# Attention scores from rows stacked by DMA instead of replicated projections

## The chip, the cores and the metric

The kernel runs on one core of a Trainium2 chip. The metric is the device time of that core in microseconds (us); a run's time is the median of several executions. The engines are called PE (TensorE), DVE (VectorE), ACT (ScalarE), POOL (GpSimd) and SP (SyncE, which here only issues DMAs).

## The reference

One transformer layer with a modulation by `c`: attention with 16 heads of 8 channels over 8 sequences of 256 tokens, and a mixture of 8 experts (top 2) with a shared one.

```python
mod = (silu(c) @ wmod)                       # sa, ca, ga, sb, cb, gb for each sequence
h = layernorm(x) * (1 + ca) + sa             # x is 8 x 256 x 128
q, k, v = h @ w_q.T, h @ w_k.T, h @ w_v.T    # 16 heads of 8
weights = softmax(einsum('bqhd,bkhd->bhqk', q, k) * 8 ** -0.5)
x = x + ga * (concat_heads(weights @ v) @ w_o.T)
h = layernorm(x) * (1 + cb) + sb
scores = softmax(h @ gate_w.T); cw = top-2 weights of scores + gate_b
routed = sum_e cw_e * (swiglu((h @ w1_e.T + b1) * (h @ w3_e.T + b3)) @ w2_e.T + b2_e)
return x + gb * (routed + shared expert)
```

## The kernel before

There are two parts. The **attention part** works on one sequence (256 tokens, two tiles of 128) per stage; the **FFN part** works on chunks of 512 tokens with nine experts each. Nothing of the FFN part's matmuls or elementwise work is touched, only where its operands lie.

The attention part is a software pipeline. A *body* `b` (from -2 to 7) has 16 *slots*, one for each head, and in it three sequences are at work: sequence `b + 2` is normalised and projected, the query scores of `b + 1` are made and their maxima taken, and `b` gets its key scores, exponentials and the product with V. Each engine has its own program with the same body, and tables such as `QK_AT` say in which slot a step stands; semaphores join them. Each engine runs its steps strictly in that order, and so does the queue of SP.

The products must be more exact than one pass of float32r allows, so that each operand is split into a high part (rounded to float32r) and a low part (the rest). `product` (lines 1060 to 1064) issues three matmuls: high x high, low x high, high x low. For the scores the three terms are put into the contraction. Each head has 8 channels, and 32 partitions of an operand hold for one head: high, low and high (or high, high and low) of its 8 channels and two rows for the maximum and two of -1, so that one matmul gives the score less the row's maximum.

To get these 32 rows for each head, the weights themselves are replicated: `wrep` has each head's 8 columns three times and 8 of zero. `qk_step` (1084) makes 24 matmuls of 256 columns a body, in slots 5, 8, 11 and 14, one group of four heads at a time. `hi_part` (515, ACT) rounds each of the four PSUM banks, `stacked` (746, DVE) subtracts it and leaves the mix of high and low in `stage`, and `copy_group` (418, POOL) copies the queries to `Qst` and writes the keys four times into `Kx`, each time with all but one head's 32 rows at zero. So every score matmul contracts over the full 128 partitions: `scores_q` (1108) one of 512 columns (two heads' keys) into a bank, `scores_k` (1121) two of 256.

The maxima of the query scores (`maximum`, 756, DVE) are transposed by PE (`maximaT`, 1151), split on ACT and DVE (`maxima_hi`, `maxima_lo`), and put into rows of `Qst` by four small DMAs on SP for each half of the heads (`maxima_rows`, 359). The key scores of heads 0 to 7 and 8 to 15 wait for their half's four DMAs (`mrow`).

`attend` (1135) is the product with V: 128x32 tiles of the array, four heads beside each other, in slots 5, 9 and 13 and in slot 0 of the next body. `normalise` (485) is on ACT, `h_lo` on DVE. In the last body `root2` (554) on ACT takes the square roots for the second normalisation, which changes ACT's table twice.

Bodies 2 to 5 are a loop of two bodies that runs twice; the others are written out.

Of the kernel before, what the change touches and what calls it, by code (L numbers as in the profile page):

```python
# [25 lines left out]
def block_kernel(nc, x_d, w4_d, cT_d, wmod_d, w13_d, w2_d, b13_d, b2_d, sb2_d, gw_d, gb_d, ident_d, cols_d, rev_d, y_d):  # L26
    fp32, f32r = mybir.dt.float32, mybir.dt.float32r
    ALU, ACT, AX = mybir.AluOpType, mybir.ActivationFunctionType, mybir.AxisListType
    P = 128
# [23 lines left out]
    XNT_AT, H_AT, HL_AT = 2, 3, 3  # L53
# [3 lines left out]
    MAXT1_AT, PARTS1_AT = 0, 1  # L57
    MAXT0_AT, PARTS0_AT = 9, 11
    OT_AT, DIV_AT = (5, 7), (4, 8)
    CT_AT, CHI_AT, CLO_AT = 13, 13, 13  # L60
    QK1_AT, STACK1_AT = (2, 4, 6, 8), (2, 4, 6, 8)
    XNT1_AT, H1_AT, HL1_AT = 0, 0, 0
    STD_AT, RSTD_AT = 2, 4
    GUARD_AT, GAB_AT, GA_AT, GA_OUT_AT = 2, 9, 12, 14
    MHI0_AT, MHI1_AT = 9, 0

    X2T_AT, GATE_AT = (4, 6, 7), (8, 9, 11)
    ROOT_AT, H2_AT, GEXP_AT = 1, (4, 6, 8), 12
    VAR_AT, XN2_AT, H2L_AT = 1, (2, 3, 4), (6, 7, 8)
# [7 lines left out]
    OUT_AT, RES_AT, ST2_AT = 15, 15, 1  # L77
    DMA = 16

    cwd = nc.dram_tensor("cw_scratch", (NE, NT * P), fp32, kind="Internal").ap()  # L80

    ctx = ExitStack()
    with ctx:
# [11 lines left out]
        wrep = [sb(f"wrep{n}", [P, 2, H, 4, HD], f32r) for n in range(2)]  # L95
# [17 lines left out]
        shift1 = sb("shift1", [P, NT])  # L113
        ident = sb("ident", [P, P])
        cols = sb("cols", [P, 3 + J])
        rev = sb("rev", [P, NE])
        zcol = sb("zcol", [P, 1])
# [4 lines left out]
        hiS = [sb(f"hiS{n}", [P, 2, S], f32r) for n in range(2)]  # L122
        stage = sb("stage", [P, 2, G, S], f32r)
        Qst = [sb(f"Qst{n}", [P, G, S], f32r) for n in range(2)]
        Kx = sb("Kx", [P, 2, H, S], f32r)
# [3 lines left out]
        mhl = sb("mhl", [8, 2, 2, S], f32r)  # L129
# [28 lines left out]
        H2h = Kx[:, 0, 0:H // 2, :].rearrange("p a b -> p (a b)")  # L158
        H2l = Kx[:, 0, H // 2:H, :].rearrange("p a b -> p (a b)")
# [3 lines left out]
        cwT = stage[:].bitcast(fp32).rearrange("p a g s -> p (a g s)")  # L163
        xn2 = [hiS[n][:].bitcast(fp32).rearrange("p a b -> p (a b)") for n in range(2)]
# [32 lines left out]
        wrep_done = sem("wrep_done")  # L197
# [24 lines left out]
        stage_ready = sem("stage_ready")  # L222
        copied = sem("copied")
# [3 lines left out]
        m_split = sem("m_split")  # L227
        mrow = [sem(f"mrow{n}") for n in range(2)]
# [68 lines left out]
        def bodies(e, body):  # L297

            for b in range(-2, 2):
                body(b, b % 2)  # L300
            with e.Fori(0, (NB - 4) // 2) as i:
                body(2 * i + 2, 0)
                body(2 * i + 3, 1)
# [1111 lines left out]
```

## Time and profile before

| | us |
|---|---|
| median of 3 runs (362.5 to 363.11) | 362.74 |
| span of the profiled execution, first to last instruction | 365.1 |
| attention, body 0 to 7, about | 41.4 to 199 |
| FFN, about | 199 to 365 |

| engine | busy us (share) |
|---|---|
| PE | 324.1 (89%) |
| PE weight loads | 238.8 (65%) |
| DVE | 289.1 (79%) |
| ACT | 224.5 (62%) |
| POOL | 191.0 (52%) |

Busy shares are averages over both parts. The page also has the span in 40 slices, with the share of TensorE's clock that was granted in tenths (PEclk), the DMA queues, and the chain of work that ended last: PE 72%, DVE 11%, ACT 6%, DMA 3%. A timeline row names start, length, engine, line and operation, and in brackets the idle time ahead of it and who ended that. Matmuls are pipelined, so that their lengths overlap; what one costs in a stream is the distance from one start to the next.

### The profile page before, as it was taken

What the parts mean: (1) busy time and instruction counts of PE and PEld (TensorE: products, weight loads), DVE (VectorE), ACT (ScalarE), POOL (GpSimd) and SP (SyncE); (2) the same over time, 40 slices, a digit from 0 to 9 for tenths busy, and PEclk for the clock granted to TensorE, in tenths of its full rate; (3) what the DMA queues carried; (4) which work ended last, traced back from release to release, by engine and by line L of the source; (5) the groups of instructions that cost most, each with busy time, mean ns of one, the idle gap of its engine ahead of it and who ended that gap; (6) DMA issues with size and microseconds to landing.
All of it is one profiled execution on the core that took longest, in us unless ns stands there. A gap on an engine that the chain in (4) does not pass through costs nothing.

```text
span 365.1 us, 6669 instructions
## 1 busy us (share of the span) xinstructions
PE 324.1 (89%) x1948; PEld 238.8 (65%) x1948; DVE 289.1 (79%) x577; ACT 224.5 (62%) x413; POOL 191.0 (52%) x256
## 2 busy tenths in 40 slices
PE   2368898999999999999599998869999999999974
PEld 2355666777777786867387675646777777776741
DVE  2779767788888888887642689997899999998982
ACT  1444678787878778777794457562645545464441
POOL 2079927474645555578000044744557577666770
PEclk9978999999999999999885899996999999999995
DMA  6800000000000000000000051102112311121210
GB/s 194 322 7 0 4 3 4 4 2 5 4 2 4 2 2 2 1 4 3 4 0 0 7 115 53 55 17 79 35 57 86 85 52 64 59 85 57 77 38 30
DMA packets 8071, 14.81 MB, mean 41 GB/s; under 512 B 2008, under 2 KB 2400, under 8 KB 7920
## 3 DMA queue, kind: packets, MB, share of 16 engines
q1 hardware_dynamic: 8032, 14.51, 12.5%
q8 instruction: 11, 0.18, 0.2%
q14 instruction: 12, 0.10, 0.1%
q10 hardware_dynamic: 16, 0.02, 0.0%
HBM read 13.15 MB, written 1.11 MB: 39 GB/s over the span
## 4 chain that ended last, share of the span: by engine, by line
PE 72%; DVE 11%; ACT 6%; issue 5%; DMA 3%; POOL 1%; POOLq 1%; DVEq 0%; SPq 0%; ACTq 0%
PE bank L1062 12%; PE bank L1064 11%; PE bank L1063 11%; PE bank L1145 9%; PE bank L1117 7%; PE bank L1317 7%; PE bank L1131 7%; DVE M L762 3%; PE bank L1175 2%; DMA F<-in_wmod 1%; PE bank L1160 1%; DMA cwB<-cw_scratch 1%; DVE F L1034 1%; DVE st L799 1%; PE bank L1187 1%
## 5 line engine op out<-in xcount | busy, mean ns | idle before, releaser
L762 DVE TENSOR_REDUCE M<-bank 128x2 f32<-128x512 f32 x128 | 85.5, 683 | 16.0 <-PE bank L1117 15.4
L462 POOL TENSOR_TENSOR F<-F 128x512 f32<-128x512 f32 x35 | 45.6, 1303 | 91.4 <-DVE F L1034 91.4
L537 ACT ACTIVATE F<-bank 128x512 f32<-128x512 f32 x128 | 73.6, 600 | 12.3 <-PE bank L1131 10.8
L1062 PE MATMUL bank<-Kx,w13h 128*128 (+1 forms) x144 | 70.4, 489 | 0.5 <-DVE F L988 0.5
L1117 PE MATMUL bank<-Kx,Qst 128*128 128x512 f32 x128 | 58.8, 464 | 8.5 <-DVE M L762 5.9
L425 POOL TENSOR_SCALAR Kx<-stage,cols 128x256 fp32r<-128x256 f32 x128 | 60.2, 490 | 0.0
L644 ACT ACTIVATE F<-bank,b 128x512 f32<-128x512 f32 x36 | 24.8, 688 | 54.9 <-PE bank L1064 54.9
L1131 PE MATMUL bank<-Qst,Kx 128*128 128x256 f32 x256 | 53.6, 295 | 4.8 <-ACT F L537 4.8
L1064 PE MATMUL bank<-Kx,w13h 128*128 (+1 forms) x144 | 57.5, 400 | 0.0
L1063 PE MATMUL bank<-Kx,w13l 128*128 (+1 forms) x144 | 57.5, 399 | 0.0
L422 POOL TENSOR_TENSOR Qst<-stage,zcol 128x256 fp32r<-128x256 f32 x32 | 19.8, 620 | 70.7 <-DVE stage L752 58.6
L1131 PEld LDWEIGHTS bank<-Qst,Kx 128*128 128x128 f32 x256 | 48.3, 198 | 10.8 <-ACT F L537 5.5
L453 POOL TENSOR_TENSOR F<-F,cwB 128x512 f32<-128x512 f32 x32 | 46.6, 1456 | 1.2 <-DMA cwB<-cw_scratch 1.2
L1317 PE MATMUL bank<-F,w 128*128 128x512 f32 x72 | 39.9, 637 | 4.4 <-POOL F L462 3.5
L1062 PEld LDWEIGHTS bank<-Kx,w13h 128*128 128x128 f32 x144 | 27.8, 193 | 14.7 <-issue 8.3
L1145 PE MATMUL bank<-F,Vb 128*32 128x256 f32 x512 | 36.0, 401 | 1.0 <-ACT F L537 0.7
L1117 PEld LDWEIGHTS bank<-Kx,Qst 128*128 128x128 f32 x128 | 24.6, 193 | 18.1 <-DVE M L762 9.9
L1063 PEld LDWEIGHTS bank<-Kx,w13l 128*128 128x128 f32 x144 | 27.7, 193 | 12.2 <-issue 7.2
L520 ACT ACTIVATE hiS<-bank,cols 128x512 fp32r<-128x512 f32 x32 | 23.4, 733 | 16.6 <-PE bank L1064 14.8
L991 DVE TENSOR_SCALAR F<-F 128x512 f32<-128x512 f32 x36 | 32.4, 900 | 1.2
L979 DVE SCALAR_TENSOR_TENSOR F<-bank,b,F 128x512 f32<-128x512 f32 x36 | 26.7, 743 | 7.0 <-ACT F L644 6.9
L1064 PEld LDWEIGHTS bank<-Kx,w13h 128*128 128x128 f32 x144 | 27.6, 192 | 6.4
(139 smaller groups left out, 568.8 us busy)
## 6 DMA issues: line engine op xcount, KB each, us to landing
cwB<-cw_scratch SPq DMA_DIRECT2D x32, 256.0 KB, 3.2
F<-in_w SPq DMA_DIRECT2D x1, 2304.0 KB, 11.2
xs<-in_x SPq DMA_DIRECT2D x4, 256.0 KB, 4.8
Qst<-mhl SPq DMA_DIRECT2D x64, 4.0 KB
out_y<-ga_b SPq DMA_DIRECT2D x4, 256.0 KB
w<-in_w SPq DMA_DIRECT2D x1, 576.0 KB, 12.1
F<-in_wmod SPq DMA_DIRECT2D x1, 384.0 KB, 4.7
w<-in_w SPq DMA_DIRECT2D x1, 256.0 KB, 4.9
```

Source lines behind the costliest of these rows:

```text
L425: last = pool.tensor_scalar(Kx[:, par, J * g + j, :], stage[:, 1, g, :].bitcast(fp32), cols[:, 3 + j:4 + j], 0.0, ALU.mult, ALU.add)
L453: pool.tensor_tensor(X[r], pg[r], cwB[:, r, :], ALU.mult).then_inc(x_ready, 1)
L462: pool.tensor_tensor(av[r], X[r], sg[r], ALU.mult).then_inc(a_ready, 1)
L537: act.activation(pt[i % PE_RING], bank[ST_BANK + i % 2][:], ACT.Exp, scale=SCALE)\
L762: dve.tensor_reduce(out=M[:, par, i % 2, 2 * (i // 2):2 * (i // 2) + 2], in_=bank[S_BANK + i % 2][:].rearrange("p (a k) -> p a k", a=2), a ...
L1062: pe.matmul(out, hi, rhi, start=True, stop=False)
L1063: pe.matmul(out, lo, rhi, start=False, stop=False)
L1064: return pe.matmul(out, hi, rlo, start=False, stop=True)
L1117: pe.matmul(bank[S_BANK + i % 2][:], Qst[par][:, g, qt * P:(qt + 1) * P], Kx[:, par, 2 * pair:2 * pair + 2, :].rearrange("p a b -> p (a b) ...
L1131: last = pe.matmul(bank[ST_BANK + h % 2][:, k * S:(k + 1) * S], Kx[:, par, h, k * P:(k + 1) * P], Qst[par][:, h // J, :], start=True, stop ...
L1145: last = pe.matmul(bank[PV_BANK][32 * j:32 * j + 32, (g % 2) * S:(g % 2 + 1) * S], V[par][:, k, h, :], pt[h % PE_RING][:, k * S:(k + 1) * ...
L1317: last = pe.matmul(bank[Y_BANK][:], w2[:, n, :], av[n % R], start=False, stop=n == NX - 1)
```

## The change

The weights are no longer replicated. `qk_step` makes two products, q and k, of 128 partitions each: 6 matmuls a body instead of 24, in slot 6. ACT rounds both in one instruction (`hi_part`) and DVE subtracts once (`lo_part`), into `qkhl`. SP then writes the four (high and low of q and k) to a scratch in DRAM, waits for that, and reads them back with five DMAs into `Qst` and `Kst` in the stacked order; there are three such buffers (`RING`), of which the maxima's rows of a reused one are cleared by a sixth DMA from `zrows`. `copy_group`, `stage`, `wrep` and the masked `Kx` are gone. Each score matmul now contracts over the 32 rows of its own head. A slot has the pair of query scores (two tiles of queries against the keys of one head) and then the pair of key scores of the same head number.

The split of the maxima is on POOL ahead of the transpose (`maxima_split`), and ACT makes one copy of 16 rows (`maxima_out`). `normalise`, `h_lo` and the addition of the residual (`residual_sum`, except for the last two sequences) go to POOL. Some steps of the last body, `root2` and the transposes and gates of the second normalisation among them, move one slot later. In body -2 both sequence 0 and 1 are projected, and no sequence in body -1. All bodies are written out.

```diff
-    QK_AT, QKB_AT = (5, 8, 11, 14), (5, 8, 11, 14)
-    HI_AT, STACK_AT = (5, 8, 11, 14), (6, 9, 12, 15)
+    QK_AT, HI_AT, LO_AT, SECOND = 6, 6, 7, 8
+    RING = 3
...
+    qkd = nc.dram_tensor("qk_scratch", (NB, 4, P, S), fp32, kind="Internal").ap()
...
+        qkhl = sb("qkhl", [P, 2, 2, S], f32r)
+        QK = [sb(f"QK{n}", [P, 2, G, S], f32r) for n in range(RING)]
+        Qst, Kst = [[QK[n][:, k, :, :] for n in range(RING)] for k in range(2)]
...
+        def prepared(b):
+            return (0, 1) if b == -2 else (b + 2,) if 0 <= b < NB - 2 else ()
...
+            def score_rows(b):
+                n = b % RING
+                if b == 0:
+                    sp.wait_ge(rows_init, 2 * RING + 1)
+                if b >= RING:
+                    sp.wait_ge(st_mm, SLOTS * (b - RING + 1))
+                    sp.dma_start(Qst[n][3:P:4, :, :].bitcast(fp32), zrows[:]).then_inc(rows_in[n], DMA)
+                sp.wait_ge(lo_ready, b + 1)
+                sp.dma_start(qkd[b].rearrange("x p s -> p x s"),
+                            qkhl[:].bitcast(fp32).rearrange("p l a s -> p (l a) s")).then_inc(qk_out, DMA)
+                sp.wait_ge(qk_out, DMA * (b + 1))
+                sp.dma_start(QK[n][0:P:4, :, :, :].bitcast(fp32).rearrange("p a g s -> p (a g) s"),
+                            qkd[b, 0:2].rearrange("x (g i) s -> i (x g) s", g=G)).then_inc(rows_in[n], DMA)
+                for c, dst, x in ((1, Qst[n], 2), (1, Kst[n], 1), (2, Qst[n], 0), (2, Kst[n], 3)):
+                    sp.dma_start(dst[c:P:4, :, :].bitcast(fp32), qkd[b, x].rearrange("(g i) s -> i g s", g=G))\
+                     .then_inc(rows_in[n], DMA)
 
             def body(b, par):
                 if has(b, 0):
-                    maxima_rows(b, par, 1)
+                    maxima_rows(b, 1)
+                for p in prepared(b):
+                    score_rows(p)
                 if has(b, 1):
-                    maxima_rows(b + 1, 1 - par, 0)
+                    maxima_rows(b + 1, 0)
...
+            for n in range(RING):
+                pool.memset(Qst[n].bitcast(fp32), 0.0).then_inc(rows_init, 1)
+            pool.wait_ge(ones_done, 1)
+            pool.wait_ge(rows_init, RING + 1)
+            for n in range(RING):
+                pool.tensor_scalar(Kst[n], Qst[n].bitcast(fp32), ones_rows[:], 0.0,
+                                   ALU.add, ALU.add).then_inc(rows_init, 1)
...
+            def lo_part(b):
+                dve.wait_ge(hi_ready, b + 1)
+                dve.tensor_tensor(qkhl[:, 1, :, :], bank[A_BANK][:].rearrange("p (a b) -> p a b", a=2),
+                                  qkhl[:, 0, :, :].bitcast(fp32), ALU.subtract).then_inc(lo_ready, 1)
...
+                for qk in range(2):
+                    last = product(bank[A_BANK][:, qk * S:(qk + 1) * S], w4h[:, qk, :], w4l[:, qk, :],
+                                   hh[par][:], hl[par][:])
+                last.then_inc(qk_mm, 1)
...
-                pe.matmul(bank[S_BANK + i % 2][:], Qst[par][:, g, qt * P:(qt + 1) * P],
-                         Kx[:, par, 2 * pair:2 * pair + 2, :].rearrange("p a b -> p (a b)"),
-                         start=True, stop=True).then_inc(s_mm, 1)
+            def query_scores(b, i, qt):
+                g, r = i // J, slice(32 * (i % J), 32 * (i % J) + 32)
+                return pe.matmul(bank[S_BANK + i % 2][:, qt * S:(qt + 1) * S],
+                                 Qst[b % RING][r, g, qt * P:(qt + 1) * P], Kst[b % RING][r, g, :],
+                                 start=True, stop=True)
...
+                if ahead:
+                    u = SLOTS * (b + 1) + i
+                    if i == 0:
+                        pe.wait_ge(rows_in[(b + 1) % RING], rows_count(b + 1))
+                    if u > 1:
+                        pe.wait_ge(max_done, u - 1)
+                    query_scores(b + 1, i, 0)
+                    query_scores(b + 1, i, 1).then_inc(s_mm, 1)
+                if now:
+                    u = SLOTS * b + i
+                    if i % (H // 2) == 0:
+                        pe.wait_ge(mrow[i // (H // 2)], 4 * DMA * (b + 1))
...
+                    key_scores(b, i, 0)
+                    key_scores(b, i, 1).then_inc(st_mm, 1)
```

PE, around slot 5 of body 1. L1117 are query scores, L1131 key scores, L1175 the transposes of the attended values, L1062 to L1064 the projection, L1145 `attend`. Before:

```order
L1117 MATMUL bank<-Kx,Qst 128x512
L1131 MATMUL bank<-Qst,Kx 128x256 x2
L1175 MATMUL bank<-ident,OT 128x128 x4
L1062 MATMUL bank<-hh,wrep 128x256
L1063 MATMUL bank<-hh,wrep 128x256
L1064 MATMUL bank<-hl,wrep 128x256
L1062 MATMUL bank<-hh,wrep 128x256
L1063 MATMUL bank<-hh,wrep 128x256
L1064 MATMUL bank<-hl,wrep 128x256
L1145 MATMUL bank<-F,Vb 32x256 x8
L1117 MATMUL bank<-Kx,Qst 128x512
```

The same place afterwards, where L1113 are query scores, L1121 key scores, L1187 the transposes and L1157 `attend`:

```order
L1113 MATMUL bank<-QK 128x256 x2
L1121 MATMUL bank<-QK 128x256 x2
L1187 MATMUL bank<-ident,OT 128x128 x4
L1157 MATMUL bank<-F,Vb 32x256 x8
L1113 MATMUL bank<-QK 128x256 x2
L1121 MATMUL bank<-QK 128x256 x2
L1067 MATMUL bank<-hh,w4h 128x256
L1068 MATMUL bank<-hh,w4l 128x256
L1069 MATMUL bank<-hl,w4h 128x256
```

The projection has left slots 5, 8, 11 and 14 and stands once, a third of the size, behind the scores of slot 6.

The queue of SP, from the last weights to the bodies. Before, only the small copies of the maxima follow (L363):

```order
L355 DMA b<-in_b 128x36
L356 DMA F<-in_w 128x4608
L357 DMA w<-in_w 128x1152
L363 DMA Qst<-mhl 4x256 x20
L301 UNCONDITIONAL_BRANCH
```

Afterwards one body of SP from the clearing of the rows (L385) on: the store (L387), the five loads (L390, L393), and eight copies of maxima (L375), the first four of this body and the next four of the following one:

```order
L385 DMA QK<-zrows 32x1024
L387 DMA qk_scratch<-qkhl 128x4x256
L390 DMA QK<-qk_scratch 32x8x256
L393 DMA QK<-qk_scratch 32x4x256 x4
L375 DMA QK<-mrows 4x256 x8
```

The copies of the maxima for a body's first eight heads now stand behind the store and the loads of the sequence after it.

## Rows read from the trace of the kernel before

**Rows 1.** The page: granted clock in 40 slices, and the DMA queue's line.

```profile
PEclk9978999999999999999885899996999999999995
...
q1 hardware_dynamic: 8032, 14.51, 12.5%
```

**Rows 2.** Busy time by stage: window, length, PE, PEld, DVE, ACT, POOL, clock, DMA.

```profile
98.60:118.10 19.50, 18.87 (x166) 14.65 (x165) 16.45 (x33) 15.79 (x33) 9.88 (x20) 1.00 0.01 4
...
176.20:195.00 18.80, 14.78 (x107) 12.85 (x108) 8.01 (x37) 14.63 (x29) 0.00 (x0) 0.79 0.01 2
```

**Rows 3.** Timeline of PE in one body: start, us, what, [idle before].

```profile
98.55 0.40 PE L1131 MATMUL bank<-Qst,Kx 128*128 128x256 f32 x2
...
102.69 0.50 PE L1117 MATMUL bank<-Kx,Qst 128*128 128x512 f32 x1 [0.56 <-DVE M L762]
...
104.49 0.38 PE L1062 MATMUL bank<-hh,wrep 128*128 128x256 f32 x1
...
104.95 0.28 PE L1062 MATMUL bank<-hh,wrep 128*128 128x256 f32 x1
...
105.18 0.27 PE L1064 MATMUL bank<-hl,wrep 128*128 128x256 f32 x1
...
105.39 1.07 PE L1145 MATMUL bank<-F,Vb 128*32 128x256 f32 x16
...
106.73 0.40 PE L1131 MATMUL bank<-Qst,Kx 128*128 128x256 f32 x2
...
106.96 0.40 PE L1117 MATMUL bank<-Kx,Qst 128*128 128x512 f32 x1
...
110.09 0.61 PE L1145 MATMUL bank<-F,Vb 128*32 128x256 f32 x8
...
110.63 0.38 PE L1160 MATMUL bank<-ident,M 128*8 128x128 f32 x2
```

**Rows 4.** The chain that ended last: start, us, what; `attend` of slot 0.

```profile
60.39 1.07 PE bank L1145 x16
...
157.33 1.07 PE bank L1145 x16
```

**Rows 5.** Timeline of PE in the last body.

```profile
173.98 1.07 PE L1145 MATMUL bank<-F,Vb 128*32 128x256 f32 x16
...
179.96 0.38 PE L1131 MATMUL bank<-Qst,Kx 128*128 128x256 f32 x1 [4.13 <-ACT F L537]
```

**Rows 6.** Groups of one body: count, busy us, mean ns, idle before.

```profile
L752 DVE TENSOR_TENSOR stage<-bank,hiS 128x512 fp32r<-128x512 f32 x5 | 3.4, 681 | 0.0
...
L520 ACT ACTIVATE hiS<-bank,cols 128x512 fp32r<-128x512 f32 x4 | 2.9, 734 | 1.3 <-PE bank L1064 0.9
...
L425 POOL TENSOR_SCALAR Kx<-stage,cols 128x256 fp32r<-128x256 f32 x16 | 7.6, 493 | 0.0
```

**Rows 7.** Timeline: four copies of maxima, and the key scores behind them.

```profile
38.03 2.26 SPq L363 DMA_DIRECT2D Qst<-mhl  x4
...
41.44 0.30 PEld L1131 LDWEIGHTS bank<-Qst,Kx 128*128 128x128 f32 x2 [0.19 <-DMA Qst<-mhl]
```

**Rows 8.** Timeline of SP: a store to DRAM, and three loads from it.

```profile
208.57 0.33 SPq L376 DMA_DIRECT2D cw_scratch<-stage  x1
...
210.94 1.30 SPq L385 DMA_DIRECT2D cwB<-cw_scratch  x3
```

**Rows 9.** Line 385, the loads of 256 KB: from issue to landing.

```profile
DMA to landing us min/median/max: 3.0/3.2/5.8
```

**Rows 10.** Timeline of SP: the last store, 256 KB.

```profile
362.38 0.35 SPq L390 DMA_DIRECT2D out_y<-ga_b  x1
```

**Rows 11.** Timeline of the start.

```profile
12.58 0.88 ACT L494 ACTIVATE xn<-xs,shift,rstd 128x128 f32<-128x128 f32 x2 [1.20 <-DVE mod L740]
...
23.02 0.58 PE L1117 MATMUL bank<-Kx,Qst 128*128 128x512 f32 x1 [2.26 <-POOL Kx L425]
...
30.32 0.62 POOL L413 TENSOR_SCALAR w13h<-F 128x512 fp32r<-128x512 f32 x1
```

More of the change, by code:

```diff
@@ L297, in bodies, with prepared_at, rows_count, head_of @@
         def bodies(e, body):
[L299 to L303, printed above, removed]
[L304 removed]
+            for b in range(-2, NB):
                 body(b, b % 2)
         def has(b, stage_of):
[L309 removed]
+            return 0 <= b + stage_of < NB
         def early(b):
[L313 to L319 removed]
+            return b == -1
+        def prepared(b):
+            return (0, 1) if b == -2 else (b + 2,) if 0 <= b < NB - 2 else ()
+        def prepared_at(b, i, at):
+            for n, p in enumerate(prepared(b)):
+                if i == at + SECOND * n:
+                    return p
+            return None
+        def rows_count(b):
+            return DMA * (5 + 6 * (b // RING))
+        def head_of(i):
+            return i
+        def slot_of(h):
+            return h
         def o_bank(b, qt):
@@ L945, in body @@
                         concat_lo(b - 1)
-                    if i == PARTS0_AT and has(b, 1):
-                        maxima_lo(b + 1, 0)
                     if i == RES_AT and has(b, -1):
@@ L1121, in scores_k @@
-            def scores_k(b, par, h):
-                u = SLOTS * b + h
-                if h % (H // 2) == 0:
-                    pe.wait_ge(mrow[h // (H // 2)], 4 * DMA * (b + 1))
-                if isinstance(u, int) and u == 0:
-                    pe.wait_ge(ga_ready, 2)
-                if later(u - 1):
-                    pe.wait_ge(exp_done, u - 1)
-                for k in range(TB):
-                    last = pe.matmul(bank[ST_BANK + h % 2][:, k * S:(k + 1) * S], Kx[:, par, h, k * P:(k + 1) * P],
-                                    Qst[par][:, h // J, :], start=True, stop=True)
-                last.then_inc(st_mm, 1)
+            def query_scores(b, i, qt):
[3 more added lines that the diff above has]
+                                 start=True, stop=True)
@@ new lines, in key_scores, with scores @@
+            def key_scores(b, i, kt):
+                h = head_of(i)
+                g, r = h // J, slice(32 * (h % J), 32 * (h % J) + 32)
+                return pe.matmul(bank[ST_BANK + i % 2][:, kt * S:(kt + 1) * S],
+                                 Kst[b % RING][r, g, kt * P:(kt + 1) * P], Qst[b % RING][r, g, :],
+                                 start=True, stop=True)
+            def scores(b, i):
+                ahead, now = has(b, 1), has(b, 0)
+                if ahead:
[10 more added lines that the diff above has]
+                        pe.wait_ge(mrow[i // (H // 2)], 4 * DMA * (b + 1))
+                    if u == 0:
+                        pe.wait_ge(ga_ready, 2)
+                    if u > 1:
+                        pe.wait_ge(exp_done, u - 1)
+                    key_scores(b, i, 0)
+                    key_scores(b, i, 1).then_inc(st_mm, 1)
```

311 lines of the change are left out of this document (125 added, 186 removed).

## The prediction

> **What bounds the kernel now.** I first read the clock line of the page. TensorE is granted its full clock in most of the 40 slices [rows 1]. The table by stages then splits the span [rows 2]. In a steady body of the attention part, 19.5 us long, PE is busy for 18.87, DVE for 16.45 and ACT for 15.79. The reader is to see that PE is the bound there, and that in the stretch after 176.2 us no engine is, while the clock drops to 0.79. The FFN part, from about 207 us on, isn't touched and stands at its price.
>
> The timeline of PE in one body shows how tight that is [rows 3]. From the key scores at 98.55 to the next reads there is one real wait, 0.56 us for a maximum of DVE, ahead of 102.69. Everything else is matmuls end to end. The `attend` of slot 0 is a good mark, since each body has one: it starts at 60.39 in body 1 and at 157.33 in body 6 [rows 4], so bodies 1 to 5 take 96.94 us, 19.39 each. Body 6 has no projection and runs from 157.33 to 173.98 [rows 4, 5], 16.65 us.
>
> **The sum, part by part, for a steady body.**
>
> *Projection.* Two 128x256 steps of it are 0.23 us apart, 104.95 to 105.18 [rows 3], so a matmul costs 0.117. There are 24 in a body and 6 afterwards: 18 x 0.117 = 2.1 us less on PE, all of it on the path as long as PE is the bound.
>
> *Scores.* Before, a slot takes 0.23 for one 512-column matmul of queries (106.73 to 106.96 is the key pair, 0.23 as well [rows 3]). Afterwards it is two pairs of 256 columns, 2 x 0.23: no gain and no loss by columns. The two of a pair and the two pairs of a slot use the same 32 rows, so I count no overlap inside a slot. Between slots the rows change, and one matmul in sixteen places might overlap; I count nothing and keep up to 1 us of gain for the range.
>
> *Changes of the array's shape.* No row shows a 32-row matmul. The nearest is the step from 128x128 to the 128x32 tiles of `attend`: 105.18 to 105.39, 0.21 in place of 0.117 [rows 3], so 0.09 more on the way in. On the way out the last eight of the sixteen take 0.54 (110.09 to 110.63 [rows 3]) where the first eight take 0.46 of the 1.00 that 16 take, so 0.08 more. Only `attend` changes shape today. With 32-row scores each of the ten slots with other PE work goes out and back. Counting those that `attend` doesn't pay already, seven ways in and three ways out are new: 10 x 0.09 to 0.1 = 1.0 us. Bounds: nothing (the change is free) and 2 us. I take 1.0, by the row of `attend`.
>
> *DVE, ACT, POOL.* Three of the four reads of 0.68 on DVE and of 0.73 on ACT go [rows 6], and DVE's parts of the normalisation and maxima move to POOL, while POOL loses 16 copies of 0.49 [rows 6]. None of these was the bound; PE hides them, before and after. What DVE loses lets the 0.56 us wait go.
>
> So PE alone would need 19.5 - 0.56 - 2.1 + 1.0 = 17.8 us a body.
>
> *The round trip through DRAM.* It lies in each of bodies 0 to 5 and is what I think is late next. In slot 6 the projection is made. Slot 6 begins 8.18 us after the body's first key scores (98.55 to 106.73 [rows 3]). Less the 0.90 of projection in slot 5 (104.49 to 105.39), less the wait of 0.56, plus three new shape changes (0.27): 6.99. Then 0.32 for the key pair and a change, 0.87 for six matmuls with the end of the last, 0.13 until ACT starts, 0.73 for its copy, some 0.2 behind a maximum on DVE and 0.68 for the difference: the high and low halves are complete 9.9 us into the body.
>
> Then SP works in its order: store, wait, five loads, and only then the four small copies of the maxima for heads 0 to 7 of the next body, which its first key scores need. The store is 512 KB. The final store of 256 KB is issued at 362.38 [rows 10], 2.7 us ahead of the end. The busy queue moved 14.51 MB in 12.5% of 16 engines' span [rows 1], some 318 GB/s, so 256 KB more are 0.8: 3.5 us. Bounds: 2.4 (48 KB, issued at 208.57, read back from 210.94 [rows 8]) and 5.9 (that plus 464 KB at the slowest pace shown, 768 KB in 5.8 us [rows 9]). Five loads are issued at 0.45 each by three in 1.30 [rows 8]: 2.3. The four copies of maxima take 3.4 from the first issue, 38.03, to the key scores that waited for them, 41.44 [rows 7]. Sum 3.5 + 0.1 + 2.3 + 3.4 = 9.3, and up to 0.5 more if the copies queue behind 768 KB of loads. Three loads of 256 KB together took 5.8 to the last landing [rows 9], which would put 1.5 more here; I keep that for the upper end.
>
> By the Trainium skill, DMA: Bandwidth & Descriptors, Anatomy of one DMA, a transfer costs about 2.0 us fixed plus its bytes at 436 GB/s, an estimate of 3.2 us for the store; that would make each body 0.3 us shorter than my sum, while the rows have 2.7 us for half as many bytes.
>
> The body is then 9.9 + 9.3 to 9.8 = 19.2 to 19.7 us; I take 19.5. PE's 17.8 is hidden in it and PE stands still for 1.7 us ahead of slot 0. Five bodies: 97.5 against 96.9, **+0.6**. The expected 1.6 us a body is given back to SP's queue.
>
> *Body 0* has no `attend` from before and lasts 18.95 (41.44 to 60.39). Its projection comes about 9.1 us in, and 9.1 + 9.5 = 18.6 until the next body's key scores, where `attend` follows 0.4 to 1.1 us later: **+0.7**.
>
> *Start.* Today xn is made in 0.88 us from 12.58 and the first scores begin at 23.02 [rows 11]. Afterwards POOL must clear three tiles and write three of 128x1024 first; the latter wait for a sum on DVE that follows the cast of the weights, near 8.9. At the price of the copies, 0.49 for 256 elements, one is 2.0; at that of the weight split, 0.62 for 512 [rows 11], 1.24. So POOL is free at 12.6 to 14.8, xn is some 0.8 us late, and six matmuls replace 24. Halves complete near 20, the round trip for the first scores (store, five loads, 4.3 for the last of these) ends near 28. From there 16 slots at the 0.68 of a 128x512 read of PSUM [rows 6] and 2 us of other DVE work end at 41 to 42, as today at 41.44. I take **+0.3**, from -1.5 to +2.
>
> *Bodies 6 and 7.* Body 6 has no round trip, only changes of shape: **+0.4**. In body 7 ACT sits in `root2` with its two table changes, and PE's key scores wait 4.13 us for it, until 179.96 [rows 5]. It moves one slot later, after one more exponential, and DVE reaches the variances without the maxima's low half ahead of them: **-1.0**, between -2 and 0.
>
> Sum: 0.3 + 0.7 + 0.6 + 0.4 - 1.0 = +1.0. The profiled execution spans 365.1, 2.4 us above the median of 362.74. 365.1 + 1.0 = 366.1, and less 2.4 this is **363.7 us**. The unrolled loop saves two backward branches, which no wait of PE shows; nothing.
>
> **The rivals.**
>
> *Not slower: the rows come in time.* If the halves are ready at 9.4 and store and loads need 8.4 or less (2.4 for the store, as for 48 KB), SP is done before PE, which sets 17.8 us. Bodies 1 to 5 save 7.9, body 0 1.3, the rest as above: 365.1 - 7.9 - 1.3 - 0.3 - 2.4 = 353 us. Halfway there, 18.7 us a body, it is 358 to 359. The point is 7.9 us from halves to maxima; above 9.5 nothing is left. For it speaks that DMA engines are idle in this part; against it that the issues alone are 2.3 + 2.1.
>
> *A longer round trip.* Loads that read back just written memory at the pace of 768 KB in 5.8 us [rows 9], or a slow store, add 1 to 3 us a body. At +1.2 (20.7 a body) six bodies and the start give 363.7 + 7 = 371.
>
> *Weight loads that don't overlap.* If a weight load waits for a running matmul on the same 32 rows, each of 64 score matmuls costs half of 0.117 more, since it loads 128 columns where 256 stream: +3.4 on PE, 21.2 a body, so 363.7 + 5 x 1.7 = 372. Against it: today every load covers all rows and 256-column matmuls still follow at 0.117 [rows 3].
> The Trainium skill, TensorE: Matmul & The Clock Gate, The mechanism (Part 3), states that LDWEIGHTS overlaps running matmuls only when the row group differs, which is this rival; the rows at 104.95 and 105.18 speak against it for full-height loads, and no row here has a 32-row load.
>
> *The clock.* After PE stood still for 4.13 us in body 7 the clock was at 0.79 over that stage [rows 2, 5]. If 1.7 us of waiting a body, or 32 rows in place of 128, lowers it to 1.2 GHz for half of each body, PE needs 50% more: 27 us a body, over 400 us; a touch of it, 375.
>
> **How the numbers follow.** Forecast (bodies of 19.1 to 19.9, 361.3 to 366): 0.38, its own range. Rows in time, wholly or partly (353 to 361.3): 0.28. Longer round trip (366 to 376): 0.21. Weight loads: 0.05. Clock: 0.08. A measurement of this kernel can tell about 0.2%, 0.7 us, from no change. Of the forecast's 0.38, 0.08 lies below that, 0.12 within, 0.18 above. Faster 0.08 + 0.28 = 0.36, same 0.12, slower 0.18 + 0.21 + 0.05 + 0.08 = 0.52. From 354 to 371 about 0.2 is left out: the clock, the longest round trips, and a little below.
>
> **What would show it.** Right: in each of bodies 0 to 5, PE waits 1 to 2.5 us ahead of the first key scores, released by the copies of maxima; the halves are complete near 9.9 us; the store takes 3.5; projection matmuls 0.117 apart; PE's full clock. Wrong: no such wait and a body near 17.8 (rows in time); a wait for the loads themselves ahead of the query scores (a slow read-back); score matmuls over 0.15 apart (weight loads); a clock below 1 in steady bodies. The start is wrong if the first key scores are more than 2 us from 41.44.

## The result, and the profile after

| | before | after |
|---|---|---|
| median, us | 362.93 (362.5 to 364.5, 4 runs) | 454.51 (452.8 to 458.72, 4 runs) |
| ratio | | 1.252, 95% interval 1.244 to 1.261 |
| span of the profiled execution | 365.1 | 451.0 |
| first key scores of bodies 0 to 7 | 41.4, 59.3, 79.2, 98.6, 118.0, 137.5, 156.9, 173.6 | 52.7, 77.6, 108.5, 139.5, 170.5, 199.6, 230.6, 253.7 |
| from there to the end | 191.5 | 197.3 |

The change makes the kernel a quarter slower. Where two runs of a kernel lie over 1.5% apart (runs 2, 5 and 6 below), it is compared by the faster one, which is also the profiled one. The forecast was 363.7 us, in a range of 354 to 371, so it was wrong by far. Between the two spans lie 85.9 us. By the table, 11.3 of them come before the first key scores, 68.8 in the seven bodies (201.0 against 132.2 us), and 5.8 behind them.

The page of the kernel after, its row of busy shares and the rows of PE and of the granted clock in 40 slices of 11.3 us, which answer to [rows 1]:

```profile
PE 396.5 (88%) x1932; PEld 270.4 (60%) x1932; DVE 261.9 (58%) x514; ACT 202.4 (45%) x373; POOL 155.8 (35%) x164
...
PE   2037999999999999999999979999879999999983
...
PEclk9999855555555555555558555599989999999996
```

The two rows are to be read one above the other. PE is at 9, almost without a break, through all the attention bodies, and over just these slices the granted clock stands at 5 tenths: the lower of the two levels, 1.2 GHz. In the FFN it is back at 9. The first four digits of the clock's row tell nothing: the trace's clock records begin at 50.1 us, and before that, matmuls of 256 columns start 0.21 us apart (24.85 and 25.06 in the chain below), where [rows 3] have 0.117 at full clock. The records have 1.00 from 50.1 to 53.5 us and then 0.50 until 190.1. Ahead of the fall PE waited only 0.77 and 0.19 us, for maxima of DVE, and run 1 below has such waits in the same place (0.55 and 0.19) and keeps its full clock until 71.3 us. What PE did differently from [rows 1] is that its score matmuls use 32 rows of the array.

The table by stages of the kernel after (engines' busy time with counts, then granted clock, DMA share, GB/s), for two bodies, answers to [rows 2]:

```profile
139.50:170.50 31.00, 30.08 (x164) 19.85 (x164) 13.36 (x25) 12.98 (x27) 5.75 (x11) 0.50 0.16 49
170.50:199.60 29.10, 27.99 (x164) 18.07 (x164) 13.36 (x25) 12.93 (x27) 5.71 (x11) 0.56 0.17 52
```

A body of 31.00 us has 30.08 of PE at a clock of 0.50, where a steady body had 19.50 with 18.87 at full clock. DVE and ACT have less to do than before, as the change intends, and that gains nothing. There is no wait for rows from DRAM in these bodies: the round trip fits into 31 us.

PE's timeline after, with the change from products to scores in it:

```profile
129.85 0.41 PE L1068 MATMUL bank<-w4h,hl 128*128 128x128 f32 x1
130.06 0.41 PE L1069 MATMUL bank<-w4l,hh 128*128 128x128 f32 x1
...
131.05 0.81 PE L1113 MATMUL bank<-QK 32*128 32x256 f32 x4
131.64 0.64 PE L1121 MATMUL bank<-QK 32*128 32x256 f32 x4
```

Starts of the product's matmuls (128 columns each) are 0.21 us apart. In run 1 below, at a clock of 1.00, the same ones are 0.11 apart:

```profile
166.94 0.28 PE L1068 MATMUL bank<-w4h,hl 128*128 128x128 f32 x1
167.05 0.28 PE L1069 MATMUL bank<-w4l,hh 128*128 128x128 f32 x1
```

So everything on PE is slow, not the scores alone.

The start is the other place. The chain of waits of the kernel after (start, length, what), against [rows 11]:

```profile
8.30 0.33 DVE w4h L768
8.81 11.08 POOL QK L487 x3
19.89 1.58 POOL xn L459 x2
...
24.85 0.21 PE bank L1068
25.06 0.21 PE bank L1069
...
27.36 2.93 DMA qk_scratch<-qkhl
...
33.01 2.91 DMA QK<-qk_scratch
35.96 0.85 PE bank L1113 x4
```

POOL writes the three tiles of -1 rows in 11.08 us, and the first normalisation waits behind them. The first query scores start at 35.96 instead of 23.02.

### The profile page after: what moved, and what is told of

Its sections match the earlier page's. It is cut to its first block, busy times and chain, and to the rows that moved or that the text cites. A ratio compares the mean times of both kernels' runs of the same rounds, so it can differ in the third digit from the quotient of the medians.

```text
span 451.0 us, 5990 instructions
## 1 busy us (share of the span) xinstructions
PE 396.5 (88%) x1932; PEld 270.4 (60%) x1932; DVE 261.9 (58%) x514; ACT 202.4 (45%) x373; POOL 155.8 (35%) x164
## 3 DMA queue, kind: packets, MB, share of 16 engines
q1 hardware_dynamic: 19280, 25.66, 18.2%
## 4 chain that ended last, share of the span: by engine, by line
PE 76%; DVE 9%; issue 4%; POOL 3%; ACT 3%; DMA 2%; SPq 1%; POOLq 1%; ACTq 0%; DVEq 0%
PE bank L1113 15%; PE bank L1157 13%; PE bank L1067 9%; PE bank L1069 8%; PE bank L1068 8%; PE bank L1121 8%; PE bank L1321 5%; PE bank L1187 3%; DVE M L790 3%; POOL QK L487 2%; PE bank L1172 2%; DVE F L1039 1%; DVE F L984 1%; DMA F<-in_wmod 1%; PE bank L1199 1%
## 5 line engine op out<-in xcount | busy, mean ns | idle before, releaser
L790 DVE TENSOR_REDUCE M<-bank 128x2 f32<-128x512 f32 x128 | 85.9, 689 | 88.7 <-PE bank L1113 88.4
L585 ACT ACTIVATE F<-bank 128x512 f32<-128x512 f32 x128 | 74.7, 600 | 89.0 <-PE bank L1121 88.7
L1113 PE MATMUL bank<-QK 32*128 32x256 f32 x256 | 73.0, 472 | 13.9 <-DVE M L790 7.9
L1113 PEld LDWEIGHTS bank<-QK 32*128 32x128 f32 x256 | 45.9, 291 | 49.9 <-DVE M L790 28.1
L1067 PE MATMUL bank<-H2h,w13h 128*128 (+1 forms) x144 | 70.0, 486 | 0.0
L1121 PE MATMUL bank<-QK 32*128 32x256 f32 x256 | 60.0, 408 | 3.5 <-ACT F L585 3.5
L1157 PE MATMUL bank<-F,Vb 128*32 128x256 f32 x512 | 61.0, 626 | 0.0
L1069 PE MATMUL bank<-H2l,w13h 128*128 (+1 forms) x144 | 56.8, 394 | 0.0
L1068 PE MATMUL bank<-H2h,w13l 128*128 (+1 forms) x144 | 56.7, 393 | 0.0
L1121 PEld LDWEIGHTS bank<-QK 32*128 32x128 f32 x256 | 49.4, 308 | 6.5 <-ACT F L585 3.5
L688 ACT ACTIVATE F<-bank,b 128x512 f32<-128x512 f32 x36 | 24.8, 689 | 52.8 <-PE bank L1069 52.7
L1067 PEld LDWEIGHTS bank<-H2h,w13h 128*128 128x128 f32 x144 | 27.5, 191 | 13.4 <-issue 8.3
L1068 PEld LDWEIGHTS bank<-H2h,w13l 128*128 128x128 f32 x144 | 27.4, 190 | 11.8 <-issue 7.2
L1157 PEld LDWEIGHTS bank<-F,Vb 128*32 128x32 f32 x512 | 18.9, 157 | 22.1 <-issue 17.8
L1069 PEld LDWEIGHTS bank<-H2l,w13h 128*128 128x128 f32 x144 | 27.3, 190 | 6.2
L697 ACT ACTIVATE F<-bank,b 128x512 f32<-128x512 f32 x36 | 24.7, 687 | 7.2 <-PE bank L1069 6.7
```

What stands on the lines that cost most here:

```text
L585: act.activation(pt[i % PE_RING], bank[ST_BANK + i % 2][:], ACT.Exp, scale=SCALE)\
L790: dve.tensor_reduce(out=M[:, par, :, i], in_=bank[S_BANK + i % 2][:].rearrange("p (a k) -> p a k", a=2), axis=AX.X, op=ALU.max, negate=Tru ...
L1067: pe.matmul(out, hi, rhi, start=True, stop=False)
L1068: pe.matmul(out, lo, rhi, start=False, stop=False)
L1069: return pe.matmul(out, hi, rlo, start=False, stop=True)
L1113: return pe.matmul(bank[S_BANK + i % 2][:, qt * S:(qt + 1) * S], Qst[b % RING][r, g, qt * P:(qt + 1) * P], Kst[b % RING][r, g, :], start=T ...
```

## The experiments

The theory (A) was that the score matmuls' 32 rows lower the granted clock; the rivals were the waits and the late start, the changes of the array's shape, and weight loads on the same 32 rows. Each kernel's time stands beside a run of the kernel before on the same chip: 363.68 us for the first four, 363.46 for the next four, 364.83 for the last. Bodies are given from first key scores to first key scores, bodies 0 to 6.

**1. 128 rows in the changed kernel.** The scores then mix four heads and the exponent is scaled down.

```diff
-                g, r = i // J, slice(32 * (i % J), 32 * (i % J) + 32)
+                g, r = i // J, slice(0, P)
```

> The changed kernel with one edit: the score matmuls contract over all 128 rows of the stacked operands instead of one head's 32 (and the scale of the exponential is a thousandth, to keep sums of four heads finite). What this leaves out: the scores are sums over four heads, so the output is not the reference's; every instruction, its columns and its waits stay. Theory A (32 rows of the array count too little for the chip to grant the full clock): the clock is 1.00 in the bodies again, a body takes 18 to 20 us instead of 31, the time falls from 454 to about 375, of which some 11 is the late start. Theory B (the clock falls because the slow start leaves the array idle and it never recovers, whatever the operands): clock 0.5 in the bodies, 31 us each, about 450. Theory C (it is the changes of the array's shape that cost): a body near 20 but at a clock that was 0.5 already, so the clock stays at 0.5. If A holds, this run also tests the prediction's round trip: a body near 19.5 with 1 to 2 us of waiting for copies of maxima, against 17 to 18 without.

Measured: 387.48 us (385.04 to 389.92), ratio 1.066 (1.050 to 1.083). Bodies 18.2, 21.0, 20.4, 22.3, 20.1, 20.8, 16.5, first key scores at 52.9. Instructions, shapes of data, waits and DMAs are those of the changed kernel; only the rows differ (and, with them, the changes of the array's shape around the scores, for which see run 6), and 67 of the 91.6 us are back. The time is 12 us above the 375 that was expected. The page of this kernel, busy PE and granted clock:

```profile
PE   2033989798979989897968999987999999999973
...
PEclk9999999899987999999988579998999999999995
```

PE is *less* busy than in the changed kernel (84% against 88% of the span) and has the higher clock. Now waits for the round trip appear. The table by stages of this kernel, one body:

```profile
154.80:175.60 20.80, 17.92 (x162) 13.62 (x162) 13.07 (x25) 12.42 (x27) 5.41 (x10) 1.00 0.23 72
```

And its timeline, SP's queue and PE:

```profile
164.88 0.36 SPq L387 DMA_DIRECT2D qk_scratch<-qkhl  x1
...
168.99 0.63 SPq L390 DMA_DIRECT2D QK<-qk_scratch  x1
...
169.66 2.55 SPq L393 DMA_DIRECT2D QK<-qk_scratch  x4
...
172.25 2.22 SPq L375 DMA_DIRECT2D QK<-mrows  x4
174.18 0.50 PE L1113 MATMUL bank<-QK 128*128 128x256 f32 x2 [1.51 <-DMA QK<-qk_scratch]
...
175.62 0.51 PE L1121 MATMUL bank<-QK 128*128 128x256 f32 x2 [0.94 <-DMA QK<-mrows]
```

Halves complete, store, five issues, four copies, one after the other on SP. PE waits twice: 1.51 us for the loads, ahead of the query scores, and 0.94 us for the copies of the maxima, ahead of the key scores.

The clock is not full in every body of this run. The records have 0.50 from 71.3 to 74.7 and from 112.2 to 119.0 us, each time right behind such a pair of waits. PE's timeline of this kernel around the first of them:

```profile
69.49 0.50 PE L1113 MATMUL bank<-QK 128*128 128x256 f32 x2 [1.39 <-DMA QK<-qk_scratch]
71.01 0.60 PE L1121 MATMUL bank<-QK 128*128 128x256 f32 x2 [1.01 <-DMA QK<-mrows]
```

**2. 64 rows.**

```diff
+                g, r = i // J, slice(64 * (i % J // 2), 64 * (i % J // 2) + 64)
```

> The changed kernel with score matmuls over 64 rows (the half of the stacked operands in which the head lies), so that scores are sums over two heads and the output is not the reference's. Theory A says the clock depends on how much of the array works: between the runs with 32 and with 128 rows, or like one of them; a body of 18 to 20 us if 64 rows suffice, 31 if not, something between if the clock comes and goes. Theory B: no difference from 32 rows, 31 us a body.

Measured: 437.11 us, and 447.59 in a second run. Bodies of the first 24.6, 32.6, 26.9, 25.4, 21.3, 24.3, 29.3. The page of this kernel:

```profile
PEclk9999955555587599979555555799989999999996
```

With 64 rows the clock comes and goes in equal bodies, between the 128-row and the 32-row kernel.

**3. 32 rows in the kernel before**, queries and keys; nothing else of the change. The result is the reference's.

```diff
-                pe.matmul(bank[S_BANK + i % 2][:], Qst[par][:, g, qt * P:(qt + 1) * P],
-                         Kx[:, par, 2 * pair:2 * pair + 2, :].rearrange("p a b -> p (a b)"), ...
+                for a in range(TB):
+                    last = pe.matmul(bank[S_BANK + i % 2][:, a * S:(a + 1) * S], Qst[par][r, g, a * P:(a + 1) * P],
+                                    Kx[r, par, i, :], start=True, stop=True)
...
-                    last = pe.matmul(..., Kx[:, par, h, k * P:(k + 1) * P], Qst[par][:, h // J, :], ...)
+                    last = pe.matmul(..., Kx[r, par, h, k * P:(k + 1) * P], Qst[par][r, h // J, :], ...)
```

> The kernel before with one part of the change: a slot makes two 256-column query matmuls of one head and two key matmuls, each over the head's own 32 rows of the old operands. Projection, copies, maxima and start are as before. The output is the reference's. Theory A: the clock falls to 0.5 in the bodies, a body takes over 30 us (24 projection matmuls at half clock included), total over 440. Theory B (start and round trip are the cause, which this kernel doesn't have): clock 1.00, a body of 19.5 to 21, total 363 to 375.

Measured: 428.03 us (425.37 to 430.7), ratio 1.178 (1.160 to 1.196). Bodies 29.5, 25.7, 24.4, 32.2, 25.1, 24.0, 21.8. That one part, in a kernel with no round trip and no late start, costs 64 us. It is less than was expected (bodies over 30 us, over 440 in all), because the clock comes and goes instead of staying down:

```profile
PEclk9965655587797555979885555999989999999995
```

The timeline of PE of this kernel, in a stretch at full clock, prices a 32-row matmul:

```profile
96.73 0.27 PE L1064 MATMUL bank<-hl,wrep 128*128 128x256 f32 x1
96.94 0.51 PE L1119 MATMUL bank<-Kx,Qst 32*128 32x256 f32 x4
...
98.98 0.50 PE L1119 MATMUL bank<-Kx,Qst 32*128 32x256 f32 x2
99.32 0.39 PE L1134 MATMUL bank<-Qst,Kx 32*128 32x256 f32 x2
99.65 0.39 PE L1062 MATMUL bank<-hh,wrep 128*128 128x256 f32 x1
99.88 0.28 PE L1063 MATMUL bank<-hh,wrep 128*128 128x256 f32 x1
99.99 0.28 PE L1064 MATMUL bank<-hl,wrep 128*128 128x256 f32 x1
```

The single starts in it are 98.98, 99.20, 99.32, 99.44, 99.65, 99.88 and 99.99. On the same 32 rows matmuls follow at 0.12, as 128-row ones do, so their weight loads are hidden. A step over a change of shape is 0.21 (96.73 to 96.94 in, 99.44 to 99.65 out), and the step behind the first matmul in the new shape is 0.22 or 0.23 (98.98 to 99.20, 99.65 to 99.88). So each change, in or out, costs 0.09 and then 0.11: 0.2 us.

**4. The -1 rows written by DVE** instead of POOL, everything else as changed.

```diff
-                pool.tensor_scalar(Kst[n], Qst[n].bitcast(fp32), ones_rows[:], 0.0, ALU.add, ALU.add)...
+                dve.tensor_scalar(Kst[n], Qst[n].bitcast(fp32), ones_rows[:], None, ALU.add)...
```

> The changed kernel with the three writes of the rows of minus ones (128x1024 each) on DVE instead of POOL, where they took 11.1 us at the start. Theory: DVE needs about 1 us each, the first key scores come 8 to 11 us earlier than 52.7, and the time falls from 454 by as much, to 443 to 446; the clock in the bodies stays at 0.5. Rival: the first scores wait for the weights' transfers or for the round trip instead, gain under 4 us.

Measured: 447.56 us (447.5 to 447.63), 7.0 less than the changed kernel. First query scores at 28.19, first key scores at 45.7 instead of 52.7, 7.0 earlier where 8 to 11 were expected. The bodies are no shorter: 25.3, 30.9, 31.0, 31.0, 31.0, 31.0, 26.6, in sum 206.8 against 201.0, and the rest takes 193.2 against 197.3. The late start is real, costs some 7 us, and is not what keeps the clock down. (The first record of the clock in this trace is at 266 us, so its mean of 0.971 doesn't hold for the bodies; their matmuls of 256 columns are 0.213 us apart.)

**5. Two heads on different rows, matmul by matmul**, with edit 4. A slot's query pair is of head i and its key pair of the head two further in the same group.

```diff
+                for t in range(TB):
+                    if ahead:
+                        last_q = query_scores(b + 1, i, t)
+                    if now:
+                        last_k = key_scores(b, i, t)
```

> The changed kernel with the writes of minus ones on DVE, and with score matmuls of two heads in different 32-row groups alternating: query tile 0 of head i, key tile 0 of the head two further in the group of four, query tile 1, key tile 1. The output is the reference's. In the trace of the changed kernel neighbouring slots of different row groups start 13 ns apart, so the pairs should run beside each other. Theory A (the clock follows how much work the array does in a stretch): the same work in less time, so either the body shrinks at half clock, from 31 to some 24 to 26 us and the total to about 395 to 410, or, if that is dense enough, the clock comes back and the total falls under 380. Rival (the order of the pairs doesn't matter, since PE already runs the row groups beside each other across slots): 445 to 449 as in the run before with the init on DVE.

Measured: 400.73 us, and 409.24 in a second run; the first is 46.8 less than run 4. Its bodies are 22.1, 24.2, 24.3, 24.2, 25.3, 21.5, 19.3. The timeline of PE of this kernel shows the two matmuls of different rows at the same time:

```profile
120.37 0.58 PE L1112 MATMUL bank<-QK 32*128 32x256 f32 x1
120.37 0.57 PE L1120 MATMUL bank<-QK 32*128 32x256 f32 x1
120.64 0.55 PE L1112 MATMUL bank<-QK 32*128 32x256 f32 x1
120.64 0.58 PE L1120 MATMUL bank<-QK 32*128 32x256 f32 x1
```

Part of the gain is that overlap, part is a clock that rises in between (0.863 over the span against 0.733 for the changed kernel). The run doesn't separate the two. It is the best form of the change that gives the reference's result, and still 10% slower than before.

**6. 32 rows for the keys alone**, in the kernel before.

> The kernel before with the key scores alone over 32 rows; query scores keep 128 rows and 512 columns. The output is the reference's. Theory A (amount of the array at work): half of the run with both at 32 rows, so the clock is at full speed more of the time: total between 364 and 400. Rival (any 32-row matmul lowers the clock): near that run's 428.

Measured: 407.25 and 442.23 us, far apart, and both above the 364 to 400 that was expected. The profiled one is the lower. Bodies 21.2, 29.6, 24.4, 23.5, 23.5, 23.5, 20.2. The table by stages of this kernel, then its timeline of PE:

```profile
59.30:88.90 29.60, 29.48 (x173) 18.07 (x172) 15.80 (x29) 16.62 (x33) 11.87 (x23) 0.77 0.01 2
...
113.30:136.80 23.50, 23.50 (x168) 14.87 (x164) 16.34 (x32) 16.22 (x32) 9.88 (x20) 1.00 0.01 3
```

```profile
149.06 0.50 PE L1117 MATMUL bank<-Kx,Qst 128*128 128x512 f32 x1
149.50 0.50 PE L1132 MATMUL bank<-Qst,Kx 32*128 32x256 f32 x2
149.92 0.50 PE L1117 MATMUL bank<-Kx,Qst 128*128 128x512 f32 x1
```

This run prices the shape changes. Each slot goes out and back, a slot takes 0.86 us (149.06 to 149.92) instead of twice the 0.23 of 106.73 to 106.96 in [rows 3], which is two changes of 0.2 more, and the clock was full from 82.6 to 212.3 us all the same. So changes of shape cost time of their own, some 4 us a body, and they don't by themselves lower the clock: it stayed full for 130 us with 32 of them a body. Whether they have a part in it beside the 32 rows isn't shown. The second run of this kernel, with a mean clock of 0.831 against 0.918, is slower than run 3 (425.37 to 430.7), which has twice the 32-row matmuls and fewer changes of shape. Why one execution kept its clock and the other lost it stays open.

**7. Run 1 with the -1 rows on DVE and the maxima copied right behind the store**, ahead of the five loads.

```diff
+                if 2 <= b:
+                    maxima_rows(b - 1, 0)
                 sp.wait_ge(qk_out, DMA * (b + 1))
```

> The run with 128-row scores (sums of four heads, exponential's scale a thousandth, output not the reference's), with the minus ones written on DVE, and SP issuing the next body's first four copies of maxima right after the store instead of behind the five loads. By the timeline of the 128-row run a body is 10.0 (halves complete) + 4.1 (store and its wait) + 3.3 (issue of loads) + 3.4 (maxima) = 20.8. The copies (2.2) then fit beside the store's wait; key scores wait for the loads alone, which land 2 us after the last issue: about 19.5 to 19.9 a body, 5 us less over all, and 8 to 11 less from the start: 387 falls to 370 to 375. Rival: the copies wait for slot 10's transpose and hold back the loads, no gain in the body, 376 to 379.

Measured: 383.95 us (382.63 to 385.28), where 370 to 375 were expected and 376 to 379 by the rival; both missed. It is 3.5 less than run 1, whose two runs are themselves 4.9 apart. First key scores come at 43.8, 9.0 earlier, but the bodies are 20.7, 22.3, 23.5, 23.2, 21.8, 20.5 and 16.4, 9.2 more in sum, and the profiled spans are equal (383.4 and 383.2). The table by stages and PE's timeline of this kernel show what took the place of the removed wait:

```profile
110.30:133.50 23.20, 20.05 (x164) 15.29 (x163) 13.17 (x25) 12.68 (x27) 5.34 (x10) 0.87 0.21 65
```

```profile
109.74 0.80 PE L1114 MATMUL bank<-QK 128*128 128x256 f32 x2 [2.97 <-DMA QK<-qk_scratch]
110.33 0.63 PE L1122 MATMUL bank<-QK 128*128 128x256 f32 x2
110.89 1.94 PE L1158 MATMUL bank<-F,Vb 128*32 128x256 f32 x16
...
118.64 1.07 PE L1158 MATMUL bank<-F,Vb 128*32 128x256 f32 x16
```

The loads now stand behind four copies, PE waits 2.97 us for them, and after that wait the same sixteen matmuls of `attend` take 1.94 instead of 1.07: here it is a wait ahead of which the clock was full and behind which it is halved. The record has the fall at 109.0 us, within the wait. Two later waits of the same kind, 2.45 and 2.48 us up to 155.0 and 175.5, had no fall behind them.

**8. Control: the kernel before with query scores as one-head pairs of 256 columns**, still 128 rows.

> The kernel before with the query scores of one head as two 256-column matmuls over all 128 rows in place of one of 512 columns over two heads: the control for the run with 32 rows. The output is the reference's. Theory A: clock 1.00 in the bodies as before, a body of 19.4 to 20, total 363 to 367. Rival (pairs and their weight loads, not the rows, lower the clock): over 400.

Measured: 364.0 us (361.85 to 366.61, 8 runs), ratio 1.004 (0.999 to 1.009), bodies 17.9, 20.5, 19.4, 19.5, 19.5, 19.5, 16.7. The split of the 512-column matmul, which runs 1 to 3 have too, costs nothing that can be measured.

**9. Run 1 with the -1 rows on DVE and the maxima's copies issued by ACT**, to take them out of SP's queue.

```diff
+                        act.dma_start(Qst[b % RING][4 * part + 3:P:32, 2 * half + g2, :].bitcast(fp32),
+                                    mrows[8 * part + J * g2:8 * part + J * g2 + J, half, :].bitcast(fp32))...
```

> The changed kernel with all 128 rows in the score operands (so the scores mix the four heads of a group, and the exponent is scaled down by 1000: the output is not the reference's), the -1 rows written by VectorE, and the four copies of the maxima issued by ScalarE right behind its copy of the maxima out of PSUM, no longer on SP's queue behind store and five loads. Theory A (at 128 rows the clock is full, and what is left of a body beyond PE's 17.9 us of work is SP's queue: in the 128-row run with the old order it was store 4.1 us to the first load, issues 3.3, copies of maxima 3.4 one after the other): bodies of 17.9 to 19 us instead of 20.1 to 22.3, first key scores near 43.5, 362 to 370 us. Rival B (the long bodies of that run come from the loads being late or from other engines, not from the place of the maxima in the queue): bodies stay at 20 to 22 us, 378 to 384 us. Rival C (the copies' issues on ScalarE, four of some 0.6 us in each half, delay its exponentials, and PE waits for those): bodies of 19.5 to 21, 370 to 378 us.

Measured: 398.27 us (396.18 to 400.98, 4 runs), ratio 1.091 (1.081 to 1.102), worse than runs 1 and 7. Bodies 18.9, 23.7, 24.3, 23.6, 24.3, 23.6, 22.9. The mechanism of rival C holds and its size was far too small. ACT in the timeline of this kernel:

```profile
161.59 0.36 ACT L535 ACTIVATE mrows<-bank 16x256 fp32r<-16x256 f32 x1
161.98 2.11 ACTq L541 DMA_DIRECT2D QK<-mrows  x4
164.14 0.38 ACT L583 ACTIVATE OT<-bank 128x256 f32<-128x256 f32 x1 [2.19 <-issue]
```

ACT does nothing for 2.19 us while it issues the four copies, and the next exponential starts at 164.42; this comes twice in each body. The kernel's waits of PE for ACT's exponentials, summed over the span (us in total, times, longest), and its granted clock:

```profile
PE bank L1118 <- ACT F L576: 32.2, 16, 5.8
```

```profile
PEclk9999999988899888998887889999899999999995
```

The records have nine falls to 0.50 starting between 82 and 203 us, of 3.4 us each, none more than 1.4 us away from the end of one of these waits (each 1.6 to 2.3 us long there). So here too waits and the clock went together, and the run doesn't separate their prices.

No kernel here beats the one before.

## Why the prediction was wrong, point by point

*The step that failed is the price of PE's body*, "PE alone would need 19.5 - 0.56 - 2.1 + 1.0 = 17.8 us". It took every matmul at its full-clock price. PE needed 30.1 of 31.0 us, as it ran at 1.2 GHz. The cause stood among the rivals ("or 32 rows in place of 128"), with a chance of 0.08 and 27 us a body, and the range left it out. Run 1 against the changed kernel puts it at 67.8 us of span: 61.7 in the seven bodies and 6.2 behind them, with nothing at the start. Run 3 shows it apart from the rest of the change. The other half of that rival, that 1.7 us of waiting a body lowers the clock, was not what happened in the changed kernel: its bodies with the low clock hardly wait (at most 0.54 us at a time). In the kernels with 128 rows it is real, but not regular. Run 1 lost the clock behind waits of 1.39 and 1.01 us (at 71 us) and kept it behind 1.51 and 0.94 (at 175 us); run 7 lost it behind 2.97 and kept it behind 2.48.

That a body is 31 us and not twice run 1's 17.92 of busy PE has a second term in it, which the prediction put at nothing ("I count nothing"): matmuls of neighbouring heads, on different rows, run beside each other (the row at 131.05, and run 5). No run prices it in the changed kernel.

*Projection, DVE, ACT.* The instructions are those that were counted, and DVE and ACT have less to do. None of it mattered, since the bound engine got slower. That the projection saves 2.1 us of PE isn't shown by a run of its own: PE is busy for 17.92 us in run 1's body against 18.87 before.

*Changes of shape.* The term was 1.0 us from ten changes of 0.09 to 0.1. Runs 3 and 6 confirm 0.09 for the step over the change, but the step behind it pays 0.11 more, in each direction. Ten changes at 0.2 are 2.0 us, the upper bound that was kept.

*The round trip.* Nothing in the changed kernel's bodies shows it, because they got longer. At full clock, in run 1: halves complete 10.0 us into the body (forecast 9.9), store to first load 4.1 (3.6), the five issues 3.3 (2.3), copies to key scores 3.4 (3.4). The order of events on SP was right, and so was a wait for the maxima's copies (0.94 us); but the larger wait, 1.51 us, is the one for the loads ahead of the query scores, which the prediction named as a sign of being wrong. The issues were mis-sized by 1.0, as loads of this kind take 0.63 each to issue, not 0.45. This body is 20.8 us instead of 19.5, and the seven bodies cost 7.1 us more than before, two stretches at the lower clock among them, where bodies 0 to 6 were put at +1.7. So with 128 rows the change still loses some 18 us of span (24 by the medians), in the direction of "a longer round trip" (371), and beyond it, mostly because of the start. The estimate of 3.2 us for the store, by the Trainium skill, DMA: Bandwidth & Descriptors, Anatomy of one DMA, is from a section on DMAs that GpSimd issues. Here SP issues it, and the page of the profile after has 3.1 us from issue to landing.

*Start.* "+0.3, from -1.5 to +2" was 11.3. The term that was mis-sized is the -1 rows on POOL, 7.0 of it by run 4: one is 3.7 us, priced at 1.24 to 2.0 from tiles of a quarter and half of the size. By the element it is 3.6 ns, against 1.9 for the same kind of instruction on 256 elements [rows 6]; why, no run shows. The row, of the groups of the kernel after:

```profile
L487 POOL TENSOR_SCALAR QK<-QK,ones_rows 128x1024 fp32r<-128x1024 f32 x3 | 11.1, 3705 | 2.4 <-DVE ones_rows L770 2.4
```

With them on DVE (run 4) the first query scores came at 28.19 us, as put ("near 28", though for POOL), but the key scores 17.5 us later, not 13 to 14. The chain of waits of run 4 has two slots of query scores in 1.54 us of PE, 0.77 a slot where 0.68 was put; that is 1.4 of the missing 4. The same chain has six matmuls of a projection (1.2 us from 37.37) and sixteen transposing ones of `gaB` (3.71 us from 39.27) among them, at the pace of the lower clock, which the forecast's "2 us of other DVE work" left out.

*Bodies 6 and 7* can't be judged in the changed kernel. In run 1 body 6 is 16.5 against 16.7 before, where +0.4 was put, and from the key scores of body 7 to the end it is 191.1 against 191.5, where -1.0 was put.

*The rival of weight loads* (0.05; 64 times half of 0.117 is 3.7, not 3.4) falls: on the same 32 rows matmuls follow at 0.12 at full clock, 0.213 at half, both the pace of 256 columns. The Trainium skill, TensorE: Matmul & The Clock Gate, The mechanism (Part 3), has weight loads overlap running matmuls only where the row group differs; run 3's starts at 99.20, 99.32 and 99.44 show no added time on the same one, and the measurement decides.

What stays open: what exactly the chip weighs. Runs 2, 3 and 5 have kernels whose clock comes and goes in equal bodies, run 6 has it in one execution and loses it in the other, and no run tells what tips it.

## What to carry to other kernels

A matmul that contracts over fewer rows isn't cheaper in columns, and a stream of such matmuls can lose the full clock for everything around it; zero padding up to 128 rows, as the kernel before has it (three of four keys' rows are zeros), is then worth its cost (run 3 against the kernel before: 64 us). Before PE's work is priced, ask whether the new kernel keeps the array as full as the old one, and give a rival that would double every matmul a real chance. A one-off step ahead of the pipeline, such as writing constant rows on POOL, is on the path with its full length, and wants a price from a tile of its own size and form.

## What the runs showed of the hardware that was not expected

- Granted clock with PE busy in over 95% of the body: 0.50 with 32-row scores, 1.00 with 128-row ones at 86% busy (17.92 of 20.80). The Trainium skill, TensorE: Matmul & The Clock Gate, What's actually happening, says that activity releases the throttle and the default is the lower clock; here how many of its rows the matmuls used counted, and being busy did not suffice.
- Score matmuls of neighbouring heads ran beside each other in the changed kernel though the program has a key pair between them: in the row at 131.05 the four query matmuls of two heads start at 131.046, 131.059, 131.427 and 131.440, and the four key matmuls follow from 131.641. The Trainium skill, TensorE: Matmul & The Clock Gate, The mechanism (Part 3), says that MATMULs start strictly in program order; the measurement decides, and here, by their recorded starts, they did not where their 32 rows differ.
- A change of shape costs twice at full clock: 0.09 us at the change and 0.11 behind the first matmul in the new shape.
- Four DMA issues on ACT took 2.11 us, and its next instruction began 2.19 us after the one before them had ended (run 9).
- One of the traces lacks the clock's records for its first 266 us, and the mean granted clock then reads 0.971 for a kernel that ran mostly at half. The other traces, too, have their first record only at 20 to 61 us, and the page then shows 9 before it. The distance between the starts of like matmuls tells the clock without them.
